# Identity products taken out of TensorE's queue between the last recurrence blocks and the expert gates

## The chip, the cores and the metric

The kernel runs on all 8 cores of one Trainium2 chip. Its time is the device time of the slowest core in microseconds, the median of three timed runs. A separate execution was recorded by the hardware profiler; all rows and traces below are from that one, and their times count from the first instruction of the core they belong to.

The engines are TensorE (PE in the rows, its weight loads PEld), VectorE (DVE), ScalarE (ACT), GpSimd (POOL) and SyncE (SP). TensorE runs at one of two clocks, 2.4 GHz or 1.2 GHz; the profile records what was granted as 1.00 or 0.50 of the full clock, and in some stretches 0.81.

## What is computed

Four images of 224 x 224 pixels are cut into 4 x 4 patches and embedded in 128 features, with one class token ahead: 3137 tokens for each image. Then follow a gated delta-rule attention and an FFN whose weights are merged, for each image, from eight experts by gates that depend on all its tokens.

```python
h = tok(x, W, b, cls)                       # 4 x 3137 x 128
h = h + attn(layernorm(h))                  # recurrence over the tokens
h = h + ffn(layernorm(h))

def ffn(x, ...):
    gh = relu(x @ gfc1_w.T + gfc1_b)
    g = (gh @ gfc2_w.T + gfc2_b).mean(axis=1)          # 8 gates for an image
    W1m = W1 + einsum('be,efd->bfd', g, tv_W1)         # merged weights
    b1m = b1 + g @ tv_b1
    W2m = W2 + einsum('be,edf->bdf', g, tv_W2)
    b2m = b2 + g @ tv_b2
    ...
    h = relu(x @ W1m.T + b1m)
    res = x + h @ W2m.T + b2m
    return layernorm(res) * lng + lnb
```

No token can enter the FFN before the gates are known, and the gates need the last token.

## The kernel before

Two cores work on each image. Both run the whole attention, since the recurrence needs every token; each then runs the FFN for its half of the tokens. The tokens stand in 25 chunks of 128, two chunks to a step: 13 steps (`STEPS`), the last with one chunk.

The code is written out for each engine by hand. On TensorE the function `body(e, f, i, jj, c, h, m)` issues one turn of a software pipeline of seven stages, each stage working on another step: `e` embeds, `f` projects, `i`, `jj` and `c` solve the blocks of the recurrence, `h` applies them to the state, and `m` makes the attention's output of a step and its share of the gates. TensorE takes its instructions in the order written; waits are on semaphores that the other engines raise. The engines meet only in these semaphores, so a product that stands ahead of another in the queue delays it even where the two have nothing in common.

The change concerns the end of the pipeline, where fewer and fewer stages have work, and the step from there to the FFN. What stands there in the queue of TensorE:

- In stage `m`, the scaled output of a step is transposed (`transposed_output`, L1274), multiplied by the output weights (`output_product`, L1280) and added to the residual on VectorE (L934). VectorE (L960, L976, L1015) and GpSimd (L667, L672) normalise it; TensorE transposes the result (L1395), ScalarE copies it out (L534), TensorE multiplies it by the gate's first weights (L1426), and ScalarE applies ReLU and sums over the tokens (L551).
- `prepare_ffn` (L1258 to L1262) makes the layernorm rows of the FFN and opens the sum of half of the merged first weights with `W1` itself.
- Behind the last turn VectorE adds up the sums of all chunks (L1040), TensorE makes the gates from them (L1435, L1436), VectorE adds the bias (L1044, L1045) and ScalarE scales eight identity matrices by the gates (L574). TensorE adds up half of the merged first weights with these (L1440, eight products of 128 x 256, the mixing), while VectorE makes the other half (L1054). Then come the merged biases (L1444, L1446) and the FFN: hidden units (L1458) and output (L1470), in four units of tokens.

[...]

Among these stand calls of `keep_busy(count)` (L1245). It waits for the last gates of the recurrence (`gsl_ready`) and then multiplies the identity matrix by itself `count` times into bank 2, which nobody reads. `BUSY = (3, 2, 3, 2)` gives the counts of four of the places; a fifth has 2.

Of the kernel before, what the change touches and what calls it, by code (L numbers as in the profile page):

```python
# [29 lines left out]
D = 128  # L30
# [4 lines left out]
STEPS = -(-CHUNKS // G)  # L35
# [29 lines left out]

EARLY = 3

BUSY = (3, 2, 3, 2)
WARM_UP = 8
LOW, HIGH = (1, 2, 3), (4, 5, 6)  # L70
assert SECOND % G == 0 and SHARES == 2
# [8 lines left out]
def chunks(s):  # L80

    return min(G, CHUNKS - G * s)


def on(s):
    return 0 <= s < STEPS
# [6 lines left out]
def vit_tower(nc, x, pick, embed, projections, biases, taps_kvq, norm_w, WoT, bo, gfc1_wT, gfc1_b, gfc2_wT, gfc2_b,  # L93
              W1, b1, W2, b2, ln_g, ln_b, tv_W1, tv_b1, tv_W2, tv_b2, tv_ln_g, tv_ln_b, out):
    ctx = ExitStack()
    with ctx:
        def sb(name, shape):
            return ctx.enter_context(nc.sbuf_tensor(name, shape, F32))
# [20 lines left out]
        ident = sb("ident", [D, D])  # L119
# [133 lines left out]
        bank = [ctx.enter_context(nc.psum_tensor(f"bank{i}", [D, 512], F32)) for i in range(8)]  # L253
# [41 lines left out]
        def hnT_bank(s):  # L295
            return bank[7] if s < STEPS - 1 else bank[3]
# [5 lines left out]
        def at(b, w=C):  # L302
            return slice(b * w, (b + 1) * w)
# [38 lines left out]
        def of_step(t, s):  # L342

            return t[:, s * G:s * G + chunks(s), :]
# [30 lines left out]
        def flat(t):  # L375
            return t.rearrange("p a c -> p (a c)")
# [744 lines left out]
        def _(pe):  # L1121
            mm = nc.tensor.matmul
# [119 lines left out]

            half1 = bank[6][:, 0:HALF_FB * D]

            def keep_busy(count):  # L1245

                pe.wait_ge(gsl_ready, STEPS)
                for _ in range(count):
                    mm(bank[2][:, 0:D], ident[:, :], ident[:, :], start=True, stop=True)

            def prepare_ffn():

                pe.wait_ge(merge_set, 1)
                pe.wait_ge(fw_in, FFN_IN)
                pe.wait_ge(state_ready, CHUNKS)
                for i in range(2):
                    t = bank[5][:, at(i)]
                    mm(t, merge_w[:, 0, :], tvln[:, i, :], start=True, stop=False)  # L1258
                    ins = mm(t, merge_w[0:1, 1, :], ln_rows[:, i, :], start=False, stop=True)
                ins.then_inc(ln_ps, 1)  # L1260
                pe.wait_ge(o_ready, CHUNKS)
                mm(half1, ident[:, :], flat(w1nat[:, HALF_FB:FB, :]), start=True, stop=False)  # L1262

            def transposed_output(h):
                pe.wait_ge(og_ready, h + 1)
                if h == 0:
                    pe.wait_ge(P_ready, EARLY)
                if h < STEPS - 1:
                    need(pe, relu_ready, h)
                else:  # L1270
                    pe.wait_ge(ssq_ready, STEPS)
                    pe.wait_ge(P_ready, STEPS)
                for b in range(chunks(h)):
                    ins = tr(ogT_bank(h)[:, at(b)], og[:, b, :], ident[:, :])  # L1274
                ins.then_inc(ogT_ps, 1)

            def output_product(h):
                pe.wait_ge(ogT_ready, h + 1)
                for b in range(chunks(h)):
                    ins = mm(wo_bank(h)[:, at(b)], ogT[:, b, :], Wo_T[:, :], start=True, stop=True)  # L1280
                ins.then_inc(wo_ps, 1)

            def body(e, f, i, jj, c, h, m):
# [100 lines left out]
                if on(m):  # L1384
                    if m == STEPS - 2:

                        prepare_ffn()
                        transposed_output(STEPS - 1)
                        keep_busy(2)
                        output_product(STEPS - 1)  # L1390
                    if m >= STEPS - 2:
                        keep_busy(BUSY[0])
                    pe.wait_ge(hn_ready, m + 1)
                    for b in range(chunks(m)):
                        ins = tr(hnT_bank(m)[:, at(b)], of_step(hn_kept, m)[:, b, :], ident[:, :])  # L1395
                    ins.then_inc(hnT_ps, 1)
# [23 lines left out]
                    solve(c * G)  # L1420
                if on(m):
                    n = chunks(m) * C
                    if m >= STEPS - 2:
                        keep_busy(BUSY[1])
                    pe.wait_ge(hnT_ready, m + 1)
                    mm(gf_bank(m)[:, 0:n], gfc1_T[:, :], flat(of_step(hnT_kept, m)), start=True, stop=True).then_inc(gf_ps, 1)  # L1426

            turns(body)


            keep_busy(BUSY[2])
            pe.wait_ge(X6_ready, STEPS)
            pe.wait_ge(P_ready, STEPS)
            pe.wait_ge(gh_ready, 1)
            mm(bank[0][:, 0:NE], gh[:, 0:1].broadcast_to([D, D]), gfc2T[:, :], start=True, stop=True)  # L1435
            mm(bank[0][0:NE, 64:65], gfc2T[:, :], gh[:, :], start=True, stop=True).then_inc(g_ps, 1)  # L1436
            keep_busy(BUSY[3])
            for e in range(NE):
                pe.wait_ge(ident_g_ready, e + 1)
                ins = mm(half1, ident_g[:, e, :], flat(tv1[:, e, HALF_FB:FB, :]), start=False, stop=(e == NE - 1))  # L1440
# [106 lines left out]
```

## Time and profile before

| | |
|---|---|
| timed runs | 231.12, 229.85, 230.09 us; median 230.09 |
| profiled execution | 231.11 us, span of its slowest core 229.4 us |
| spans of cores 0 to 7 | 229.3, 229.4, 226.4, 225.0, 229.3, 229.2, 226.7, 224.9 us |
| busy in core 1: TensorE, VectorE, ScalarE, GpSimd | 213.3, 180.4, 134.2, 92.3 us |

The span runs from a core's first to its last instruction; what the profiled execution has beyond it, 1.7 us, is start and end. The busy times overlap and are averages over stages of different kinds. To read the end of the kernel, one takes the stretches by themselves, then the instructions of each engine in order of time: the bracket behind a row tells how long the engine was idle before it, and what released it. The granted clock is read for each core, since it differs between them. Beside the rows that show an instruction by itself, a row with "x2" or "x6" stands for that many records one behind the other, from the first start to the last end; where records of TensorE overlap, the step from one start to the next is what one costs.

### The profile page before, as it was taken

What the parts mean: (1) busy time and instruction counts of PE and PEld (TensorE: products, weight loads), DVE (VectorE), ACT (ScalarE), POOL (GpSimd) and SP (SyncE); (2) the same over time, 40 slices, a digit from 0 to 9 for tenths busy, and PEclk for the clock granted to TensorE, in tenths of its full rate; (3) what the DMA queues carried; (4) which work ended last, traced back from release to release, by engine and by line L of the source; (5) the groups of instructions that cost most, each with busy time, mean ns of one, the idle gap of its engine ahead of it and who ended that gap; (6) DMA issues with size and microseconds to landing.
All of it is one profiled execution on the core that took longest, in us unless ns stands there. A gap on an engine that the chain in (4) does not pass through costs nothing.

```text
span 229.3 us, 9456 instructions; the slowest of 8 cores (224.9 to 229.4 us)
## 1 busy us (share of the span) xinstructions
PE 213.3 (93%) x3325; PEld 181.8 (79%) x3325; DVE 180.4 (79%) x835; ACT 134.2 (59%) x562; POOL 92.3 (40%) x248
## 2 busy tenths in 40 slices
PE   7789999999999999999999999999998799999970
PEld 6466787989999989998989898987766588475960
DVE  7565879788989798989898998999877427948494
ACT  2015665767687868687777778786665234634020
POOL 4821435263546355554637364636434210002032
PEclk9659999999999999999999999999999889988886
DMA  5368891000000000000000000000000000000111
GB/s 112 80 144 212 238 300 26 4 3 3 6 3 3 4 3 1 9 0 6 1 4 3 4 3 4 4 4 3 4 0 4 0 0 3 0 1 0 49 46 57
DMA packets 9806, 7.75 MB, mean 34 GB/s; under 512 B 1277, under 2 KB 8369, under 8 KB 9760
## 3 DMA queue, kind: packets, MB, share of 16 engines
q1 hardware_dynamic: 9506, 6.78, 11.3%
q8 instruction: 27, 0.44, 0.9%
q10 hardware_dynamic: 254, 0.37, 0.8%
q14 instruction: 19, 0.16, 0.2%
HBM read 6.30 MB, written 0.85 MB: 31 GB/s over the span
## 4 chain that ended last, share of the span: by engine, by line
PE 74%; issue 8%; DVE 7%; POOL 7%; ACT 1%; POOLq 0%; DVEq 0%; ACTq 0%
PE bank L1458 5%; PE bank L1240 5%; PE bank L1241 5%; PE bank L1193 4%; PE bank L1470 4%; PE bank L1170 4%; PE bank L1354 3%; PE bank L1329 2%; PE bank L1330 2%; PE bank L1322 2%; PE bank L1426 2%; PE bank L1288 2%; PE bank L1289 2%; PE bank L1280 2%; PE bank L1220 2%
## 5 line engine op out<-in xcount | busy, mean ns | idle before, releaser
L624 POOL TENSOR_TENSOR oscale<-ovar,half_neg 128x2 f32<-128x2 f32 (+1 forms) x13 | 8.9, 687 | 35.0 <-DVE ovar L822 35.0
L1193 PE MATMUL bank<-Xd,newblk 32*32 32x32 f32 x800 | 16.6, 195 | 0.7 <-DVE newblk L805 0.6
L1170 PE MATMUL bank<-Yd,Bm 32*32 32x32 f32 x800 | 16.3, 194 | 0.0
L1240 PE MATMUL bank<-SA,xs 128*128 128x256 f32 x50 | 15.8, 399 | 0.0
L1193 PEld LDWEIGHTS bank<-Xd,newblk 32*32 32x32 f32 x800 | 11.2, 106 | 5.4 <-DVE newblk L805 1.5
L710 POOL TENSOR_SCALAR fve<-fmv 128x4 f32<-128x4 f32 (+1 forms) x4 | 1.4, 352 | 34.9 <-DVE fmv L1104 34.9
L1241 PE MATMUL bank<-SB,xs 128*128 128x256 f32 x50 | 15.3, 389 | 0.0
L661 POOL TENSOR_TENSOR expo<-euler,logit 128x4 f32<-128x4 f32 x13 | 13.3, 1022 | 4.7 <-ACT logit L480 4.6
L1170 PEld LDWEIGHTS bank<-Yd,Bm 32*32 32x32 f32 x800 | 11.2, 105 | 4.3 <-DVE Yd L816 0.9
L816 DVE STREAM_TRANSPOSE Yd<-Xd 128x64 f32<-128x64 f32 (+1 forms) x52 | 12.6, 243 | 1.8
L1458 PE MATMUL bank<-kept,w1T 128*128 x32 | 13.2, 566 | 0.0
L700 POOL COPY X<-Xd 32x64 f32<-32x64 f32 (+1 forms) x52 | 11.9, 229 | 2.4
L691 POOL COPY Y<-Yd 32x64 f32<-32x64 f32 (+1 forms) x26 | 6.0, 230 | 17.0 <-DVE Yd L816 16.5
L844 DVE SCALAR_TENSOR_TENSOR state<-state,gsl,bank 128x128 f32<-128x128 f32 x25 | 8.5, 341 | 5.1 <-PE bank L1226 5.0
L805 DVE TENSOR_TENSOR newblk<-bank,masks 128x64 f32<-128x64 f32 (+1 forms) x52 | 11.0, 211 | 1.5 <-PE bank L1170 1.0
L814 DVE TENSOR_TENSOR Xd<-bank,Xd 128x64 f32<-128x64 f32 (+1 forms) x52 | 11.1, 213 | 0.5 <-PE bank L1193 0.4
L1241 PEld LDWEIGHTS bank<-SB,xs 128*128 128x128 f32 x50 | 9.9, 199 | 1.5
L551 ACT ACTIVATE relu_h<-bank,gfc_bc 128x128 f32<-128x128 f32 (+1 forms) x25 | 8.9, 361 | 3.4 <-PE bank L1426 3.4
L507 ACT ACTIVATE vt<-kvg,vshift,knorm 128x128 f32<-128x128 f32 x25 | 10.8, 478 | 0.0
L463 ACT COPY xs<-xs 51x259 f32<-51x259 f32 (+1 forms) x13 | 5.2, 398 | 9.6 <-DVE xs L928 9.5
L442 ACT COPY ogT<-bank 128x256 f32<-128x256 f32 (+1 forms) x13 | 4.7, 364 | 9.8 <-PE bank L1274 9.8
L1031 DVE TENSOR_TENSOR_SCAN decay<-bank,ident 128x128 f32<-128x128 f32 x25 | 9.1, 405 | 1.5 <-PE bank L1376 1.4
(231 smaller groups left out, 745.4 us busy)
## 6 DMA issues: line engine op xcount, KB each, us to landing
tv<-in_L_ffn_tv_W_dram SPq DMA_DIRECT2D x16, 256.0 KB
out_dram<-y SPq DMA_DIRECT2D x3, 256.0 KB, 2.4
xt<-in_x_dram SPq DMA_DIRECT2D x1, 331.5 KB
rhs_all<-in_projections_dram ACTq DMA_DIRECT2D x1, 257.0 KB
w1nat<-in_L_ffn_W_dram SPq DMA_DIRECT2D x1, 256.0 KB
w2nat<-in_L_ffn_W_dram SPq DMA_DIRECT2D x1, 256.0 KB
xt<-in_x_dram SPq DMA_DIRECT2D x1, 204.0 KB
cwA<-in_taps_dram SPq DMA_DIRECT2D x2, 96.0 KB
```

Of the source, the lines that this page charges most:

```text
L507: ins = nc.scalar.activation(vt[jj % 2][:, b, :], kvg[jj % 5][:, b, D:2 * D], ACT.Identity, bias=vshift[:, b:b + 1], scale=knorm[jj % 3][: ...
L661: nc.gpsimd.tensor_tensor(expo[:, :], euler[:, :], logit[:, :], ALU.pow).then_inc(expo_ready, 1)
L700: ins = nc.gpsimd.tensor_copy(X[jj % 2][sub(r), 0:n, sub(r)], Xd[jj % 3][sub(r), 0:n, :])
L805: nc.vector.tensor_tensor(newblk[k][:, 0:n, :], split(blk, n, SUB), masks32[:, MASKED.index(k), :].unsqueeze(1).broadcast_to([D, n, SUB]), ...
L814: nc.vector.tensor_tensor(Xd[s % 3][:, 0:n, :], split(level_ps(k)[1], n, SUB), Xd[s % 3][:, 0:n, :], ALU.add).then_inc(X_of, 1)
L816: nc.vector.transpose(flat(Yd[s % 3][:, 0:n, :]), flat(Xd[s % 3][:, 0:n, :])).then_inc(Y_of, 1)
L1170: ins = mm(blk[sub(r), b], Bm[s % 3][sub(r), b, sub(r)], Yd[s % 3][sub(r), b, :], start=True, stop=True)
L1193: ins = mm(xps[sub(r), b], newblk[k][sub(r), b, :], Xd[s % 3][sub(r), b, :], start=True, stop=True)
L1240: mm(t, xs[f % 2][:, now:now + C], SA[:, 0:256], start=True, stop=False)
L1241: return mm(t, xs[f % 2][:, before:before + C], SB[:, 0:256], start=False, stop=True)
L1458: mm(bank[(0, 1, 4, 5)[k]][:, 0:w], w1T[:, k, :], flat(hnT_kept[:, bass.ds(first[0] + slots[0], len(slots)), :]), start=True, stop=True).t ...
L1470: ins = mm(bank[(2, 7)[u % 2]][:, at(t)], hid[u % 2][k][:, at(t)], w2T[:, k, :], start=(k == 0 and t == 0), stop=(k == FB - 1), skip_group ...
```

## The change

`BUSY`, `keep_busy` and all its calls are taken out. They were:

- in the turn with m = 11 (`STEPS - 2`): two products between the last output transpose and the last output product, three ahead of the transpose of the normalised rows (L1395), two ahead of the gate product (L1426);
- in the turn with m = 12: three and two at the same two places;
- behind the last turn: three ahead of the gate sums (L1435), two between them and the mixing (L1440).

That makes 17 products, all 128 x 128. No other instruction is added, moved or changed; the waits on `gsl_ready` that stood at the head of each call go with them.

```diff
--- before.py
+++ after.py
@@ -65,7 +65,6 @@
 
 EARLY = 3
 
-BUSY = (3, 2, 3, 2)
 WARM_UP = 8
 LOW, HIGH = (1, 2, 3), (4, 5, 6)
 assert SECOND % G == 0 and SHARES == 2
@@ -1242,12 +1241,6 @@
 
             half1 = bank[6][:, 0:HALF_FB * D]
 
-            def keep_busy(count):
-
-                pe.wait_ge(gsl_ready, STEPS)
-                for _ in range(count):
-                    mm(bank[2][:, 0:D], ident[:, :], ident[:, :], start=True, stop=True)
-
             def prepare_ffn():
 
                 pe.wait_ge(merge_set, 1)
@@ -1386,10 +1379,7 @@
 
                         prepare_ffn()
                         transposed_output(STEPS - 1)
-                        keep_busy(2)
                         output_product(STEPS - 1)
-                    if m >= STEPS - 2:
-                        keep_busy(BUSY[0])
                     pe.wait_ge(hn_ready, m + 1)
                     for b in range(chunks(m)):
                         ins = tr(hnT_bank(m)[:, at(b)], of_step(hn_kept, m)[:, b, :], ident[:, :])
@@ -1420,21 +1410,17 @@
                     solve(c * G)
                 if on(m):
                     n = chunks(m) * C
-                    if m >= STEPS - 2:
-                        keep_busy(BUSY[1])
                     pe.wait_ge(hnT_ready, m + 1)
                     mm(gf_bank(m)[:, 0:n], gfc1_T[:, :], flat(of_step(hnT_kept, m)), start=True, stop=True).then_inc(gf_ps, 1)
 
             turns(body)
 
 
-            keep_busy(BUSY[2])
             pe.wait_ge(X6_ready, STEPS)
             pe.wait_ge(P_ready, STEPS)
             pe.wait_ge(gh_ready, 1)
             mm(bank[0][:, 0:NE], gh[:, 0:1].broadcast_to([D, D]), gfc2T[:, :], start=True, stop=True)
             mm(bank[0][0:NE, 64:65], gfc2T[:, :], gh[:, :], start=True, stop=True).then_inc(g_ps, 1)
-            keep_busy(BUSY[3])
             for e in range(NE):
                 pe.wait_ge(ident_g_ready, e + 1)
                 ins = mm(half1, ident_g[:, e, :], flat(tv1[:, e, HALF_FB:FB, :]), start=False, stop=(e == NE - 1))
```

## Rows read from the trace of the kernel before

**Rows 1.** Span and mean granted clock of two of the eight cores.

```profile
core 1: 229.4 us, clock 0.941
core 2: 226.4 us, clock 0.963
```

**Rows 2.** Core 1: busy us and (instructions) per engine, granted clock, DMA.

```profile
183.30:190.30 7.00, 6.65 (x49) 5.81 (x49) 2.57 (x10) 2.83 (x12) 1.47 (x4) 1.00 0.01 2
190.30:195.20 4.90, 4.90 (x26) 4.11 (x26) 3.59 (x10) 1.97 (x7) 0.00 (x0) 1.00 0.00 0
195.20:222.00 26.80, 26.80 (x137) 19.99 (x136) 19.21 (x54) 9.96 (x18) 2.72 (x4) 0.84 0.05 14
```

**Rows 3.** Core 1, TensorE by time: start, us, instruction, [idle before, releaser].

```profile
183.34 0.33 PE L1274 MATMUL bank<-ident,og 128*128 128x128 f32 x1 [0.40 <-DVE og L828]
...
184.34 0.83 PE L1249 MATMUL bank<-ident 128*128 128x128 f32 x6
185.01 0.38 PE L1395 MATMUL bank<-ident,kept 128*128 128x128 f32 x2
...
185.86 0.70 PE L1426 MATMUL bank<-kept,gfc_T 128*128 128x256 f32 x2
...
187.69 0.49 PE L1426 MATMUL bank<-kept,gfc_T 128*128 128x128 f32 x2
...
188.98 0.36 PE L1435 MATMUL bank<-gfc2T,gh 128*128 128x8 f32 x2
189.27 0.19 PE L1436 MATMUL bank<-gh,gfc2T 128*8 128x1 f32 x2
...
190.27 3.72 PE L1440 MATMUL bank<-tv,ident_g 128*128 128x256 f32 x16 [0.16 <-ACT ident_g L574]
```

**Rows 4.** Core 1, the other engines by time, same stretch.

```profile
184.15 0.60 DVE L1015 TENSOR_SCALAR kept<-kept,mv,rstd 128x128 f32<-128x128 f32 x2 [0.87 <-POOL rstd L672]
...
187.37 0.27 ACT L534 COPY kept<-bank 128x128 f32<-128x128 f32 x1
```

**Rows 5.** Core 1, line 1249: ns minimum/median/maximum, first and last start.

```profile
L1249 PE MATMUL bank<-ident x34: 272/275/377, 183.5 to 189.8; 128*128 128x128 f32 x34
```

**Rows 6.** Core 2: busy us per engine and granted clock.

```profile
177.60:182.20 4.60, 3.19 (x20) 2.18 (x19) 2.06 (x9) 1.23 (x7) 1.02 (x3) 1.00 0.00 0
182.20:185.70 3.50, 3.50 (x19) 3.50 (x18) 1.67 (x6) 0.64 (x2) 1.32 (x3) 0.51 0.00 0
```

**Rows 7.** Core 4: busy us per engine and granted clock.

```profile
182.00:185.40 3.40, 3.34 (x16) 3.34 (x17) 1.37 (x6) 0.27 (x1) 1.30 (x4) 0.50 0.00 0
```

**Rows 8.** Core 2, TensorE by time.

```profile
182.00 0.33 PE L1274 MATMUL bank<-ident,og 128*128 128x128 f32 x1 [0.40 <-DVE og L828]
...
183.37 1.49 PE L1249 MATMUL bank<-ident 128*128 128x128 f32 x6
...
188.87 0.36 PE L1435 MATMUL bank<-gfc2T,gh 128*128 128x8 f32 x2
```

**Rows 9.** Core 1 near the start: busy us per engine and granted clock.

```profile
4.90:7.30 2.40, 0.08 (x1) 0.11 (x1) 2.27 (x5) 0.00 (x0) 2.21 (x3) 1.00 0.49 135
7.30:15.20 7.90, 6.88 (x20) 4.25 (x20) 3.73 (x16) 0.67 (x2) 3.35 (x10) 0.50 0.50 102
15.20:20.90 5.70, 5.70 (x18) 4.79 (x18) 2.44 (x14) 1.47 (x8) 1.25 (x2) 0.50 0.59 161
```

**Rows 10.** Core 1 near the start, TensorE by time.

```profile
10.57 0.80 PE L1144 MATMUL bank<-rhs_all,WcT 128*128 128x128 f32 x2
...
16.21 1.06 PE L1240 MATMUL bank<-SA,xs 128*128 128x256 f32 x2
17.06 1.06 PE L1241 MATMUL bank<-SB,xs 128*128 128x256 f32 x2
```

**Rows 11.** Core 1, end of the FFN on TensorE.

```profile
220.80 1.25 PE L1470 MATMUL bank<-w2T,kvg 128*128 128x128 f32 x8
```

**Rows 12.** Core 2, end of the FFN on TensorE.

```profile
217.17 1.17 PE L1470 MATMUL bank<-w2T,kvg 128*128 128x128 f32 x8
```

## The prediction

> **What bounds the kernel now.** Begin with the spans of the cores: the slowest, core 1, takes 229.4 us, core 2 takes 226.4 [rows 1]. The time is that of the slowest core, and four of them (0, 1, 4 and 5, in the table of spans above) end close together at the top, so a loss on any of these counts.
>
> Next take the table of stretches of core 1 [rows 2]. From 190.3 us to 222.0 TensorE is busy for all of 4.90 and 26.80 us. Whatever delays the mixing products at 190.3 us therefore delays the end by as much, and whatever makes TensorE slower behind that point is paid in full. The stretch from 183.3 to 190.3 looks just as full, 6.65 of 7.00 us, but this is where the removed products stand: 34 records between 183.5 and 189.8 us, of 275 ns each as the records overlap [rows 5]. They start about 0.11 us apart (six in the 0.67 us from 184.34 to the next product at 185.01 [rows 3]), so they hold TensorE for 34 x 0.11 = 3.7 us. Without them about 6.65 - 3.7 = 3.0 us of work are left in 7.0.
>
> The rows by time show what those 7 us really wait for. The transpose at 185.01 needs the scaled hidden row, which VectorE ends at 184.15 + 0.60 = 184.75 [rows 3, 4]; the gate product at 187.69 follows ScalarE's copy of 187.37 + 0.27 = 187.64 [rows 3, 4]; the mixing at 190.27 waits for ScalarE's scaled identity [rows 3]. It is a chain of short steps on four engines, with TensorE as one of them.
>
> The last view is the granted clock. It is 1.00 (2.4 GHz) in core 1 from 183.3 to 195.2 [rows 2]. It is not so everywhere: core 2 stood at 1.00 from 177.6 to 182.2, where TensorE was busy for 3.19 of 4.60 us, and then at 0.51, the half level of 1.2 GHz, from 182.2 to 185.7 [rows 6]; core 4 stood at 0.50 from 182.0 to 185.4 [rows 7]. Both came back while TensorE worked without a break (3.50 of 3.50 and 3.34 of 3.40 us), and a good part of that work was the products that now go.
>
> **The change part by part.**
>
> *The products themselves.* Seventeen products (34 records) leave the queue. Nobody reads bank 2 there; the next to write it is the FFN's output product, behind 200 us. Most of them lay in waits. One place was on the path: the transpose at 185.01 could have begun at about 184.80, when its row was ready, but six records were ahead of it. That gives back 0.2 us, which passes through the gate product, ReLU and copy to the mixing. At 187.06 the later transpose is held as well, but ScalarE is still busy with the ReLU before it and takes it no earlier; nothing is added. **-0.2 us.**
>
> *The wait in each call.* It is on the last gates of the recurrence, which were done some us before; it never held, and its removal is worth nothing. No wait is added.
>
> *The clock.* With 3.0 us of work left in 7.0, TensorE will do less there than it did in core 2 ahead of the fall, 3.19 us in 4.60 [rows 6]. So I expect every slow core to fall to half somewhere between 183 and 190 us. At the start of core 1 the other direction can be seen: the clock is at 0.50 through 7.3 to 15.2 us though TensorE is busy for 6.88 of 7.90, and still through 15.2 to 20.9, where it never stops [rows 9]; only then does it rise. Full clock thus came back behind 3.4 us of unbroken work in core 4 [rows 7] and behind 5.7 us in core 1 at the start [rows 9]; these are my two ends. Unbroken work now begins at the mixing products, about 190.3 us.
>
> What that costs in the mixing: its 16 records take 3.72 us at full clock, 0.23 each [rows 3]. At half clock two records of the same shape start at 16.21 and the next group at 17.06, 0.43 each [rows 10]. Each record at half costs 0.20 us more. In 3.4 us at half there are 8 of them, 1.6 us lost; in 5.7 us there are 13, 2.6 us. Since the latest of four slow cores decides, I take 5 us: 11.6 records, **+2.3 us**. Nothing covers it: the FFN's products stand behind the mixing in the same queue, which has no idle time to the end [rows 2].
>
> What it costs in the chain ahead: a product of two 256-column records takes 1.06 us at half [rows 10] against 0.70 [rows 3], +0.36; one of two 128-column records 0.80 [rows 10] against 0.49 [rows 3], +0.31, once for the gate product and once, by the same row, for the transpose; the two gate sums of 0.36 and 0.19 us [rows 3] at most double, +0.55. All of it is 0.31 + 0.36 + 0.31 + 0.55 = 1.5 us, if the clock is down from 184.8 us on. If it falls only behind 188 us, the gate sums alone pay, say 0.4. I take **+1.0 us**, two thirds of the way, as the low stretch before 183.3 us already puts the cores near a fall (cores 2 and 4).
>
> The sum is 2.3 + 1.0 - 0.2 = **+3.1 us**, with ends 1.6 + 0.4 - 0.2 = 1.8 and 2.6 + 1.5 - 0.2 = 3.9. The profiled execution took 231.11 us with its span of 229.4; the three timed runs have a median of 230.09. On the profiled one the sum gives 234.2, on the median 233.2. The difference of 1.0 us belongs to the execution, so I forecast from the median: **233.2 us**.
>
> *A rule that speaks against this.* In rows 6 the clock fell in core 2 although its TensorE never paused for long: 1.41 us of idle in 4.60 us, in several pieces. The Trainium skill, "TensorE: Matmul & The Clock Gate", section "Why this matters for your kernels", puts a drop in mid-kernel down to long idle gaps between bursts of products. By that rule the short waits left here would keep the full clock, and the change would be the first rival below. The trace does not agree, since cores 2 and 4 fell without a long gap.
>
> **The rivals.**
>
> *The clock holds (not slower).* The products were only in the way: no core that sets the time loses its clock between 183 and 196 us, and the 0.2 us at the transpose are the whole effect: 230.09 - 0.2 = 229.9 us. For it: core 1 did not fall where core 2 did, and stands at 1.00 right behind it [rows 2]. Against it: the waits of core 1 between 183 and 190 us are as long as those ahead of core 2's fall, and nothing fills them any more. It decides if the granted clock of all four slow cores is 1.00 from 184 to 195 us.
>
> *A fall that is soon made good.* The fall comes only behind 188 us and the clock is back some 2 us into the mixing: 2 us at half are 5 records, 1.0 us, with 0.4 for the gate sums and -0.2: +1.2, 231.3 us. For it: where in that stretch a fall comes is not the same from core to core. Against it: all four slow cores would need it at once. Without the products a core that falls has, besides, less to wait for than now: core 2 needed 6.87 us from its last output transpose at 182.00 to the gate sums at 188.87 [rows 8], core 1 only 5.64 (183.34 to 188.98 [rows 3]). That is 1.2 us, much of it six fillers that took 1.49 us at half [rows 8] instead of 0.83 [rows 3]; such a run of before is itself slow.
>
> *The late throttle shifts.* Core 1 has 0.84 in the mean over its FFN [rows 2] and ends its last product at 220.80 + 1.25 = 222.05 [rows 11]; core 2 ends it at 218.34 [rows 12], though its gate sums came only 0.1 us sooner [rows 3, 8]: 3.6 us less. If a slower mixing kept that lower grant away altogether, 233.2 - 3.6 = 229.6 us. For it: the cores would enter the FFN less evenly. Against it: the FFN's products are the same, and TensorE enters them as densely.
>
> **How the numbers follow.** The forecast gets 0.76, the clock that holds 0.12, the fall made good 0.08, the late throttle 0.04. A measurement of this kernel can tell about 0.5%, 1.15 us, from no change: the bounds are 228.9 and 231.2. The forecast, 1.8 to 3.9 us above the median, is slower throughout: 0.76; half of the 231.3 case adds 0.04, less a little for an overrated fall: slower 0.78. The clock that holds, the other half of the fall made good and most of the late throttle are the same: 0.20. Faster is left with 0.02. The range runs from 230.8, which takes in the fall made good, to 234.4, which is the upper end, 230.09 + 3.9 = 234.0, and 0.4 for a transpose and ReLU that I priced by near rows. It holds about 0.8 and leaves out the clock that holds.
>
> **What would show it.** In the changed kernel the slow cores should stand at half clock at 188 us and into the mixing, with full clock back between about 194 and 197 us; the mixing should take 5.3 to 6.3 us instead of 3.72; and the first FFN product should begin some 3 us later than before. The gate sums should begin 0.2 to 1.5 us later, or 0.2 us sooner if the clock falls late. A clock of 1.00 through the mixing in the slow cores would make the forecast wrong, and so would an FFN that runs at another grant than before.

## The result, and the profile after

The changed kernel takes 233.76 us in the median of four runs (232.44 to 234.11), the kernel before 230.55 us in its four (229.85 to 231.12). The ratio is 1.013 (95% interval 1.008 to 1.017): slower, by 2.9 us by that ratio (the two medians differ by 3.2). The forecast was 233.2 us in a range of 230.8 to 234.4. The profiled execution took 234.11 us.

Spans and mean granted clock of four of the cores, as in [rows 1]:

```profile
core 0: 229.3 us, clock 0.935
core 1: 227.3 us, clock 0.941
...
core 4: 232.1 us, clock 0.950
core 5: 232.3 us, clock 0.920
```

The slowest are now cores 4 to 7 (231.9 to 232.3 us), no longer 0, 1, 4 and 5. (The mean clock of core 4 leaves out its start: its clock records begin only at 20.8 us, though its products ahead of that took as long as at half clock, 1.06 us for 128 x 256 as in [rows 10].) The stretches of core 5, the slowest, cut at the same events as [rows 2]: the chain of short steps, the mixing with the biases, the FFN (columns: stretch, its length; busy us and instructions of TensorE, its weight loads, VectorE, ScalarE, GpSimd; granted clock; DMA share and GB/s). A product is two records here, as the 17 removed ones were 34 [rows 5]; a transpose is one.

```profile
183.40:191.40 8.00, 4.43 (x14) 2.50 (x14) 2.53 (x10) 2.71 (x12) 1.45 (x4) 0.59 0.00 0
191.40:198.10 6.70, 6.70 (x26) 5.44 (x26) 3.59 (x10) 2.00 (x7) 0.00 (x0) 0.73 0.00 0
198.10:225.10 27.00, 26.93 (x138) 20.03 (x136) 19.37 (x54) 9.95 (x18) 2.73 (x4) 0.84 0.05 16
```

The first of them was 7.0 us long and 95% full at a clock of 1.00; it is now 8.0 us long with 4.43 us of work, at 0.59. The second was 4.9 us and is 6.7 us, at 0.73. The FFN has 0.84 as before, and 27.0 us for 26.8. The clock by itself, in the same core:

```profile
178.90:184.80 5.90, 3.93 (x22) 2.50 (x20) 2.72 (x13) 1.61 (x8) 1.61 (x3) 1.00 0.00 0
184.80:195.10 10.30, 7.31 (x20) 5.06 (x21) 5.39 (x16) 4.45 (x17) 0.74 (x2) 0.50 0.00 0
195.10:198.10 3.00, 3.00 (x19) 2.45 (x17) 0.16 (x2) 0.00 (x0) 0.00 (x0) 1.00 0.00 0
```

At 184.8 us it falls to the half level, 1.2 GHz, behind a stretch in which TensorE worked for 3.93 of 5.90 us, and it is back at 195.1 us, 3.7 us into the mixing. The same is in the records of all eight cores: they fall between 180.2 and 184.8 us and are back between 193.8 and 196.0. TensorE by time in core 5, against [rows 3]:

```profile
183.42 0.33 PE L1267 MATMUL bank<-ident,og 128*128 128x128 f32 x1 [0.40 <-DVE og L827]
...
184.89 0.69 PE L1385 MATMUL bank<-ident,kept 128*128 128x128 f32 x2 [0.30 <-DVE kept L1014]
186.04 1.22 PE L1414 MATMUL bank<-kept,gfc_T 128*128 128x256 f32 x2 [0.46 <-ACT kept L533]
...
188.31 0.80 PE L1414 MATMUL bank<-kept,gfc_T 128*128 128x128 f32 x2 [0.84 <-ACT kept L533]
189.90 0.57 PE L1422 MATMUL bank<-gfc2T,gh 128*128 128x8 f32 x2 [0.80 <-DVE gh L1039]
190.40 0.20 PE L1423 MATMUL bank<-gh,gfc2T 128*8 128x1 f32 x2
191.40 5.52 PE L1426 MATMUL bank<-tv,ident_g 128*128 128x256 f32 x16 [0.81 <-ACT ident_g L573]
...
198.16 7.72 PE L1444 MATMUL bank<-kept,w1T 128*128 x16
...
223.78 1.25 PE L1456 MATMUL bank<-w2T,kvg 128*128 128x128 f32 x8
```

Counted from the transpose of the last output (L1267 now, L1274 before), core 1 before reached the mixing in 190.27 - 183.34 = 6.93 us; core 5 now takes 191.40 - 183.42 = 7.98 us, 1.05 more. The mixing takes 5.52 us where it took 3.72, 1.80 more. The last product ends at 225.03, which is 41.61 us behind that transpose; before it was 222.05 - 183.34 = 38.71 [rows 3, 11]. That is 2.90 us more: 1.05 and 1.80 are nearly all of it, and the FFN itself adds nothing.

The brackets of core 5 show that the queue is empty and waits: 0.30 us ahead of the transpose at 184.89, 0.46 and 0.84 ahead of the gate products, 0.80 and 0.81 ahead of the gate sums and the mixing. What was filled is idle now, and the products that are left run at half speed.

Not every fall comes from the change. Cores 3, 4, 5 and 7 fell at 184.4 to 184.8 us, where six cores of the kernel before held. Cores 0, 1, 2 and 6 fell at 180.2 to 182.3 us, no later than 0.3 us behind their last output transpose, where the first of the removed products had stood; cores 2 and 4 of the kernel before fell there as well [rows 6, 7]. Those two were back after 3.4 us. The four are back only after 13.7 us, as core 6 shows:

```profile
182.01 0.43 PE L1267 MATMUL bank<-ident,og 128*128 128x128 f32 x1 [0.40 <-DVE og L827]
182.80 0.79 PE L1273 MATMUL bank<-Wo_T,ogT 128*128 128x128 f32 x2 [0.35 <-ACT ogT L441]
...
190.00 6.54 PE L1426 MATMUL bank<-tv,ident_g 128*128 128x256 f32 x16 [0.81 <-ACT ident_g L573]
```

So the removed products had done two things: in some cores they kept the clock, in others they brought it back.

### The profile page after: what moved, and what is told of

It is laid out like the page before. It is cut to its first block, busy times and chain, and to the rows that moved or that the text cites. A ratio compares the mean times of both kernels' runs of the same rounds, so it can differ in the third digit from the quotient of the medians.

```text
span 232.1 us, 9388 instructions; the slowest of 8 cores (227.3 to 232.3 us)
## 1 busy us (share of the span) xinstructions
PE 213.4 (92%) x3291; PEld 179.6 (77%) x3291; DVE 180.3 (78%) x835; ACT 134.1 (58%) x562; POOL 92.3 (40%) x248
## 4 chain that ended last, share of the span: by engine, by line
PE 71%; issue 10%; POOL 8%; DVE 7%; ACT 2%; POOLq 0%; DVEq 0%; ACTq 0%
PE bank L1444 5%; PE bank L1239 4%; PE bank L1240 4%; PE bank L1192 4%; PE bank L1456 4%; PE bank L1169 4%; PE bank L1347 3%; PE bank L1414 2%; PE bank L1426 2%; PE bank L1323 2%; PE bank L1322 2%; PE bank L1315 2%; PE bank L1219 2%; PE bank L1393 2%; PE bank L1281 2%
## 5 line engine op out<-in xcount | busy, mean ns | idle before, releaser
L1240 PE MATMUL bank<-SB,xs 128*128 128x256 f32 x50 | 15.8, 399 | 0.0
```

What stands on the lines that cost most here:

```text
L1240: return mm(t, xs[f % 2][:, before:before + C], SB[:, 0:256], start=False, stop=True)
```

## The experiments

Theory: the removed products held TensorE's clock through a sparse stretch, or brought it back there; without them it stands at half, and the loss is made at the mixing and, less, in the chain ahead. Its rivals are named with each run. The kernel before took 228.79 us in the comparison of the first four runs and 230.32 us in that of the others; each ratio is against its own.

### Only the early twelve, or only the late five

The first run takes out the products around the gate sums and keeps those ahead of them:

```diff
-            keep_busy(BUSY[2])
             pe.wait_ge(X6_ready, STEPS)
...
-            keep_busy(BUSY[3])
             for e in range(NE):
```

> Keeps the twelve products between the output transpose of the last step and its gate product, leaves out the five around the gate sums. Clock theory: full clock holds through the chain to about 188 us in the slow cores; behind that some cores fall around the gate sums and start the mixing at half, others hold, so the slowest core loses less than in the changed kernel: 230.5 to 232.5 us, with the mixing at 3.7 us in cores that hold and about 5.5 in those that fall. Rival (the loss is made in the chain ahead of the gate sums, the mixing matters little): as before, 230.0 to 230.6 us.

It took 232.55 us, a ratio of 1.013 (1.008 to 1.019). Stretches and TensorE of its core 5:

```profile
184.00:191.20 7.20, 5.58 (x38) 4.85 (x39) 3.54 (x12) 3.60 (x15) 0.74 (x2) 1.00 0.01 2
191.20:194.60 3.40, 3.40 (x10) 2.69 (x9) 2.44 (x6) 0.93 (x4) 0.00 (x0) 0.50 0.00 0
```

```profile
183.20 0.33 PE L1274 MATMUL bank<-ident,og 128*128 128x128 f32 x1 [0.40 <-DVE og L828]
...
188.85 0.36 PE L1434 MATMUL bank<-gfc2T,gh 128*128 128x8 f32 x2 [0.80 <-DVE gh L1040]
...
190.13 5.41 PE L1438 MATMUL bank<-tv,ident_g 128*128 128x256 f32 x16 [0.81 <-ACT ident_g L574]
...
196.78 3.70 PE L1456 MATMUL bank<-kept,w1T 128*128 x8
```

The chain is as before: 188.85 - 183.20 = 5.65 us to the gate sums (5.64 before [rows 3]), at a clock of 1.00. The five products that are missing leave TensorE idle around the gate sums, the clock falls at 191.2 us, one microsecond into the mixing, and the mixing takes 5.41 us. In six of the eight cores it fell between 190.0 and 191.5 us, and in all six the mixing takes 5.41 us. Core 3 kept full clock; core 6 fell at 182.0, was back at 185.4 and kept it from there. This puts a price on the mixing alone: 1.7 us (5.41 for 3.72), with nothing lost ahead of it. The rival, that the chain makes the loss and the mixing matters little, falls. The time by itself does not show this: 232.55 us lies just above the range, and the ratio is that of the changed kernel, so by it nothing was given back. The loss is some 3.0 us, more than the 1.7: this core also had the lower grant in the FFN, 0.81 of the clock, which core 0 of the same execution, 228.1 us long, did not have (more on that below).

The second run is the reverse: it keeps `keep_busy(BUSY[2])` and `keep_busy(BUSY[3])`, five products, and takes out the twelve.

> Keeps only the five products around the gate sums. Clock theory: the fall at 182 to 185 us comes as in the changed kernel and the chain pays its 0.9 us, but the work around the gate sums brings full clock back earlier, around 191 to 193 us, so the mixing takes 4 to 5 us instead of 5.5: 231.5 to 233 us. Rival (once down, only the FFN brings the clock back): as the changed kernel or 0.5 us slower, since the five products stand in the way at half clock: 233.5 to 234.5 us.

It took 231.23 us, a little under its range, a ratio of 1.011 (1.007 to 1.015). Its core 5:

```profile
182.00:187.50 5.50, 4.02 (x10) 2.18 (x11) 1.74 (x7) 1.61 (x7) 1.51 (x4) 0.50 0.00 0
187.50:192.30 4.80, 4.80 (x21) 4.39 (x20) 2.85 (x8) 3.13 (x11) 0.00 (x0) 0.50 0.02 3
192.30:196.20 3.90, 3.90 (x23) 3.19 (x22) 1.74 (x6) 0.00 (x0) 0.00 (x0) 1.00 0.00 0
```

```profile
182.08 0.48 PE L1274 MATMUL bank<-ident,og 128*128 128x128 f32 x1 [0.40 <-DVE og L828]
...
187.57 1.49 PE L1249 MATMUL bank<-ident 128*128 128x128 f32 x6
...
190.36 4.58 PE L1435 MATMUL bank<-tv,ident_g 128*128 128x256 f32 x16
...
196.18 4.13 PE L1453 MATMUL bank<-kept,w1T 128*128 x9
```

The fall comes early, at 182.0 us, and the five products run at half clock, six records in 1.49 us. But the clock is back at 192.3 us, and the mixing takes 4.58 us instead of 5.52. From the output transpose to the first FFN product it takes 196.18 - 182.08 = 14.10 us; the changed kernel took 198.16 - 183.42 = 14.74. Over the eight cores it is 13.18 to 14.54 us, against 14.66 to 15.88 in the changed kernel, though the mixing begins 0.2 to 0.3 us later behind the output transpose than there. So products that stand in the way at half clock still paid for themselves, since they brought the clock back sooner. The rival, that only the FFN brings it back, falls, as it does in the changed kernel itself, whose clock came back within the mixing. Neither part of the seventeen does the work of the whole.

### The same queue, one row

Here all seventeen stay, with 128 columns as before, but read one row of the identity on each side:

```diff
-                    mm(bank[2][:, 0:D], ident[:, :], ident[:, :], start=True, stop=True)
+                    mm(bank[2][:, 0:D], ident[0:1, :], ident[0:1, :], start=True, stop=True)
```

> All seventeen products stay in their places, but with one row of the identity on each side instead of 128 (bank 2 is not read). TensorE's queue is as full as before. Theory A (what matters is that TensorE counts as busy in the profile): as before, full clock, 230.0 to 231.0 us. Theory B (products of one row do not hold the clock, as the one-row products at the start did not bring it up): half clock from 182 to 185 us until behind 194 us, and the products hold up the chain at half speed on top of it: 233.5 to 235.5 us.

237.76 us, a ratio of 1.036 (1.031 to 1.042): theory B, but dearer than its range, since the clock came back later than the 194 us that it named. Its core 3:

```profile
178.90:185.00 6.10, 4.69 (x27) 3.38 (x27) 2.92 (x13) 1.44 (x8) 1.60 (x3) 1.00 0.00 0
185.00:202.00 17.00, 17.00 (x54) 12.98 (x53) 5.15 (x14) 4.55 (x17) 0.74 (x2) 0.50 0.00 1
```

```profile
183.24 0.33 PE L1274 MATMUL bank<-ident,og 128*128 128x128 f32 x1 [0.40 <-DVE og L828]
...
188.70 1.65 PE L1249 MATMUL bank<-ident 1*128 1x128 f32 x6
...
195.93 6.72 PE L1440 MATMUL bank<-tv,ident_g 128*128 128x256 f32 x16
...
203.89 2.41 PE L1458 MATMUL bank<-kept,w1T 128*128 x5
```

TensorE is busy for 17.00 of 17.00 us from 185.0 to 202.0, and the clock stands at half for all of it. The busy share that the profile shows did not tell whether the clock would hold. Each call now holds up the chain at half speed (six records in 1.65 us, for 0.83 at full clock in [rows 3] and 1.49 at half in [rows 8]), the mixing begins 195.93 - 183.24 = 12.7 us behind the output transpose where it was 6.93, and it runs at half almost to its end (6.72 us). It also separates the two things that the removed products did: as things in the queue they delay the chain (12.7 us to the mixing, for 7.98 without them in the changed kernel, both for the most part at half clock), and what they gave was the clock alone. The waits of `keep_busy` are all kept here, so their removal is not the cause either.

### The changed kernel once more

> The changed kernel itself beside the four runs ahead of this one. Clock theory: half clock from 180 to 185 us until 193 to 197 us in every core, and the loss is that of the first comparison, 2.2 to 3.9 us over the kernel before; kept early or late products (the runs ahead) each give back a part of it. Rival (the loss came from the lower grant in the FFN, which differs from execution to execution): under 1 us over the kernel before where no core shows 0.81.

233.94 us, a ratio of 1.014 (1.010 to 1.019), 3.3 us: the loss of the first comparison again, inside its interval. In its profiled execution all eight cores fell between 180.3 and 184.9 us and were back between 192.9 and 195.3. All eight had the lower grant for 4 to 15 us of the FFN, so the case that the rival names did not occur here. The profile after decides: a core without the lower grant, core 0, is 229.3 us long, where cores of the kernel before without it are at most 226.7 (cores 2, 3, 6 and 7), and core 5 has lost its 2.85 us before the FFN begins. The rival, that it was the grant in the FFN, falls.

### More products where cores 2 and 4 had fallen

Before the change cores 2 and 4 fell at 182 us [rows 6, 7]. Six more products went into the waits ahead of that:

```diff
                 if on(m) and m < STEPS - 1:
+                    if m == STEPS - 2:
+                        keep_busy(2)
                     transposed_output(m)
...
                 if on(m) and m < STEPS - 1:
+                    if m == STEPS - 2:
+                        keep_busy(2)
                     output_product(m)
...
                         prepare_ffn()
+                        keep_busy(2)
                         transposed_output(STEPS - 1)
```

> The kernel before with six more identity products, two each ahead of the transpose and the output product of the last full step and two behind the layernorm rows. Clock theory: the falls that cores 2 and 4 show at 182 us in the kernel before go away, every core stays at 1.00 from 20 us to the FFN, and the executions that lost up to 1.2 us there lose it no more: 229.6 to 230.3 us, 0 to 0.7 us under the kernel before. Rival (six products more only delay the chain): 0.2 to 0.6 us slower than before, with the falls still there.

228.76 us, a ratio of 1.000 (0.997 to 1.004). The falls are gone: no core of the profiled execution is under 1.00 from 21.1 us to the FFN's end. Core 5, the stretch ahead of the last output transpose and the two behind it, and then core 0 from 3 us on:

```profile
178.90:183.30 4.40, 4.38 (x31) 3.82 (x31) 2.26 (x10) 0.56 (x3) 1.61 (x3) 1.00 0.00 0
183.30:188.70 5.40, 5.09 (x38) 4.34 (x37) 1.82 (x8) 2.54 (x11) 0.74 (x2) 1.00 0.01 3
188.70:193.60 4.90, 4.89 (x26) 4.14 (x26) 3.59 (x10) 2.01 (x7) 0.00 (x0) 1.00 0.00 0
```

```profile
3.00:21.10 18.10, 14.83 (x51) 11.13 (x51) 10.39 (x43) 3.43 (x15) 7.36 (x16) 0.62 0.56 132
21.10:188.00 166.90, 164.09 (x3103) 143.82 (x3103) 140.05 (x695) 117.07 (x519) 78.69 (x213) 1.00 0.09 26
188.00:222.00 34.00, 30.31 (x178) 23.12 (x178) 26.19 (x77) 13.05 (x29) 4.09 (x6) 1.00 0.05 16
```

The time stayed where it was all the same. Core 5 is 225.0 us long, but core 0 has 226.7, and it never fell at 182 us: it lost its time at the start, where it stands at half clock until 21.1 us. The cores that fell at 182 us in the kernel before, 2 and 4, were ahead there: they had full clock at the start from 18.4 and 18.2 us on, core 1 only from 20.9. In the kernel before their fall had only brought them level with the late cores: the first FFN product came at 195.1 and 195.4 us in cores 2 and 4, at 195.2 in core 1. The slowest core here is one that comes late out of the start, and a gain in the others is no gain.

Then the third product ahead of each transpose of the normalised rows was taken out of this kernel, `BUSY = (2, 2, 3, 2)`:

> The kernel with six more identity products, with two instead of three ahead of the transposes of the normalised rows. If those third products were what held the transpose by 0.2 us, the gate sums begin 0.2 us earlier in every core and no core falls to half before the FFN: 0 to 0.4 us under the kernel before in the median, since the slowest core is by now set by the half clock at the start. Rival (one product fewer lets the clock fall): some cores at half around 185 to 195 us, 0.5 to 2.5 us slower.

229.91 us, a ratio of 0.996 (0.994 to 0.999). Core 5:

```profile
181.79 0.33 PE L1274 MATMUL bank<-ident,og 128*128 128x128 f32 x1
...
183.26 0.44 PE L1400 MATMUL bank<-ident,kept 128*128 128x128 f32 x2
...
187.28 0.36 PE L1440 MATMUL bank<-gfc2T,gh 128*128 128x8 f32 x2
```

The transpose now starts 1.47 us behind the output transpose, where it was 1.67 [rows 3], and the gate sums 187.28 - 181.79 = 5.49 us behind it, where it was 5.64: 0.2 us at the transpose, of which 0.15 arrive. The clock held. The ratio does not price this product by itself, since the six further ones are in this kernel too.

### The same at the start

If the half clock at the start sets the slowest core, products in the waits there should be worth more than all the others. Two kernels carried the last one on, one with products of ones in two waits, one with five more in the folding of the weights:

```diff
+START = (7, 0, 0, 4)
...
+            def keep_warm(count):
+                for _ in range(count):
+                    mm(bank[7][:, 0:D], ones[:, :], ones[:, :], start=True, stop=True)
...
             def transpose_weights():
+                keep_warm(START[0])
...
                 if on(f):
+                    if f == 0:
+                        keep_warm(START[3])
                     pe.wait_ge(xs_shifted, f + 1)
```

> The kernel of the run ahead, and products of ones with themselves in two waits at the start: seven ahead of the transpose of the embedding weights, four ahead of the first gate product. Clock theory carried over: the clock falls later or comes back sooner at the start, and the half stretch of 10 to 14 us gets one step shorter in most cores: 1 to 3 us faster than before. Rival (the products at half clock only stand in the way of the weight folding): 1 to 2 us slower than before.

228.35 us, a ratio of 0.991 (0.988 to 0.994): 2.1 us faster than the kernel before by the ratio, and 1.6 us in the median than the run ahead (229.91), on which it is built. Core 1, in a stretch where it had stood at 0.50 [rows 9]:

```profile
7.40:12.50 5.10, 4.88 (x29) 3.46 (x28) 3.62 (x16) 0.67 (x2) 3.48 (x10) 1.00 0.27 56
```

In the profiled execution cores 1, 2 and 6 have no half clock at the start any more, and cores 4 and 5 only 3.4 us of it. Cores 0, 3 and 7 pass the start at full clock but fall at about 34 us instead, for 3.4 to 6.8 us. The half stretch became shorter, as the clock theory had it, and in part it only moved.

The second kernel adds five products to it:

```diff
-START = (7, 0, 0, 4)
+START = (7, 2, 3, 4)
...
                 keep_warm(START[1])
                 pe.wait_ge(WcT_ready, 1)
...
                 ins.then_inc(gate_ps, 1)
                 keep_warm(START[2])
```

> As the run ahead, with five products more between the products that fold the projection weights (two ahead of the wait for the transposed weights, three behind the folding). Clock theory: full clock holds through the folding in most cores, which then ends at about 10 us instead of 14, and the first projections run at full clock: 2 to 5 us faster than before. Rival (one-row products among them let the clock fall all the same): at half clock the products add up to 16 x 0.2 us to the path: 1 to 3 us slower than before.

228.37 us, a ratio of 0.991 (0.988 to 0.994), at the low end of the 2 to 5 us forecast. Core 1, the stretches that answer to [rows 9], and three spans:

```profile
4.90:7.30 2.40, 2.40 (x19) 2.32 (x18) 2.27 (x5) 0.20 (x1) 2.21 (x3) 1.00 0.77 162
7.30:13.40 6.10, 5.99 (x38) 4.62 (x37) 3.71 (x15) 0.67 (x2) 3.42 (x10) 1.00 0.36 64
13.40:16.00 2.60, 2.45 (x13) 1.90 (x13) 1.89 (x12) 0.56 (x3) 1.26 (x2) 1.00 0.92 206
```

```profile
core 1: 223.9 us, clock 0.990
core 2: 222.9 us, clock 0.988
...
core 5: 226.3 us, clock 0.976
```

Full clock holds in every core from about 7 us on, through the folding and the first projections; in [rows 9] core 1 stood at 0.50 there until 20.9 us. Both kernels beat the kernel before and the changed one. Seven of the cores are now 222.9 to 224.5 us long; core 5 with 226.3 is one that had the lower grant in the FFN for longer. The five products more moved nothing in the median.

## Why the prediction came out as it did

- *What bounds the kernel, and where the loss lands.* As forecast: the mixing and the chain ahead of it, passed on in full to the end (2.85 us at the first FFN product, 2.90 at the last).
- *The products themselves, -0.2 us.* The transpose of the changed kernel starts 1.47 us behind the output transpose instead of 1.67, and it waits for VectorE: -0.20, as priced. The trimmed kernel shows the same by itself, with 0.15 at the gate sums.
- *The fall.* It was forecast for the slow cores between 183 and 190 us; it came in all eight. In cores 3, 4, 5 and 7 it came at 184.4 to 184.8, inside that stretch but at its early end; in 0, 1, 2 and 6 at 180.2 to 182.3, ahead of it, and there not for want of the removed products. So nearly the whole chain ran at half clock, not two thirds of it.
- *The chain, +1.0 us.* Measured 1.05 net of the 0.2, so 1.25. The gate product of 256 columns went from 0.70 to 1.22 us, +0.52 where I had +0.36: the start of the kernel before has products of this shape of 1.22 us at half clock too (L1142, at 8.70 us), and I took a row of 1.06. What makes the two differ was not tried. The gate product of 128 columns and the transpose gave +0.31 each (0.80 and 0.69 us), as priced. The two gate sums gave 0.57 + 0.20 - 0.36 - 0.19 = +0.22, not up to +0.55: the second hardly changes with the clock. Of these 1.36 us 1.25 arrive.
- *The mixing, +2.3 us.* This term was too large: 1.80 in the slowest core, 1.71 to 1.80 in cores 4, 5 and 7. I took 5 us at half clock because the latest core decides; these three were at half for 3.5 to 3.7 us of it. The cores that stayed at half for longest (mixing 6.35 to 6.65 us in cores 0, 1, 2 and 6, beyond my 6.3) had reached the mixing 1.3 us sooner or more, began the FFN at 196.0 to 197.9 us, ahead of core 5 at 198.16, and did not decide. Late arrival and late return did not add up in one core of this execution, and I had added them. The error here, 0.5 too much, and that in the chain, 0.25 too little, cancel in part: 2.85 for 3.1. That the sum came nearer than its largest term is luck.
- *The late throttle, 0.04.* The premise that it belongs to cores 0, 1, 4 and 5 was wrong. It went to cores 4 to 7. For the slowest core nothing changed, its FFN at 0.84 both times.
- *The rule on long idle gaps.* No wait of TensorE was longer than 0.55 us from 177 us to the fall, in any core, nor longer than 0.84 us from there to the mixing. By the rule in the Trainium skill, "TensorE: Matmul & The Clock Gate", section "Why this matters for your kernels", that a drop comes from long idle gaps between bursts, the clock would have held here; the trace does not agree.

## What to carry to other kernels

Work that nobody reads can be worth its place on TensorE: where short waits follow one another ahead of a dense stage, look at the granted clock of each core behind them, and price the dense stage at half clock before taking such work out. Fill waits, but leave the last slot ahead of a ready-to-run product empty (0.15 us here), and use products of full height, since one-row products filled the queue and lost the clock all the same. Then ask which stretch sets the slowest core: here keeping the clock at 182 us in two cores gave nothing, while the same trick at the start gave another 1.6 us.

## What I had not expected

The lower grant in the FFN moves about. In the profile before, core 2 ran the FFN at full clock while core 1, on the same die, had 0.84 [rows 2]:

```profile
195.20:222.00 26.80, 23.14 (x136) 17.17 (x136) 21.75 (x67) 9.93 (x18) 4.08 (x6) 1.00 0.07 20
```

In the profile after, cores 0 to 3 have full clock there, as core 0 shows, and 4 to 7 the lower grant:

```profile
198.00:222.00 24.00, 23.13 (x136) 17.16 (x136) 19.12 (x54) 9.93 (x18) 2.72 (x4) 1.00 0.05 17
```

In the profiled executions of the two runs with late products only and with six products more, no core had it. It is worth up to 3.6 us to the core that has it throughout [rows 11, 12], more than the whole change, and is probably the main reason why the times of one kernel differ by about 1% here. The Trainium skill, "TensorE: Matmul & The Clock Gate", section "Seeing it yourself", describes a limit on peak current that takes a whole die to 13/16 when three of its cores run dense products. The profile after agrees for cores 4 to 7; cores 0 to 3, with the same work, and the pair of cores before do not. What decides which cores get it was not tried and stays open; so does why the run with the early twelve, by the spans of its cores, had it in each of its executions.
